# A four-layer graph network's dense aggregations: row operands in two scaled fp16 parts instead of three bf16 parts

## The chip, the cores and the metric

The kernel runs on one core of a Trainium2 chip. The metric is the device time of one execution in microseconds, lower is better. A core has five engines that run their own instruction streams and meet through semaphores: TensorE (matmuls; PE in the views, its weight loads PEld), VectorE (DVE), ScalarE (ACT), GpSimd (POOL) and SyncE (SP), which here only issues DMAs. Matmul results land in PSUM, eight banks of 512 fp32 values on each of 128 partitions; everything else is in SBUF.

## The reference

Four layers, each a graph layer and a feed-forward layer, over 3125 nodes of 256 features; every sublayer gets the layer norm of x. The edges are 25000 random pairs in both directions and the self loops, 53125 in all. The parts that the change touches are the graph layers of the third and the fourth layer:

```python
# third layer
x = x + _L2_gnn_ref(_layernorm(x, axis=-1), edge_index, L2_gnn_W, L2_gnn_b)
# fourth layer: twice, from sources to targets (mean) and back (mean)
def _hconv(x, W, b, src, dst, n):
    xt = x @ W
    ones = jnp.ones(src.shape, xt.dtype)
    D = jax.ops.segment_sum(ones, src, num_segments=n)
    B = jax.ops.segment_sum(ones, dst, num_segments=n)
    Dinv = jnp.where(D > 0, 1.0 / D, 0.0)
    Binv = jnp.where(B > 0, 1.0 / B, 0.0)
    m = jax.ops.segment_sum(xt[src], dst, num_segments=n) * Binv[:, None]
    out = jax.ops.segment_sum(m[dst], src, num_segments=n) * Dinv[:, None]
    return out + b
h = _prelu(_hconv(x, W1, b1, src, dst, n), a)
h = _hconv(h, W2, b2, src, dst, n) + x
return _prelu(h, a)
```

The third layer's graph part multiplies the nodes by a weight matrix, adds a bias and sums the rows of each node's neighbours.

## The kernel before

The nodes are held as 25 tiles of 128 rows (`NT`), x in SBUF for the whole program. The program is a row of stages; between stages stands a barrier of all engines, and inside a stage each engine has its own program, written out by hand with semaphores.

Early stages sort the edges and count them into cells: a cell is a 128x128 fp16 matrix that says how many edges lead from one tile of nodes to another. The 625 cells (25 x 25), and 27 more for cells that overflow (`SPILL`), lie in device memory, one copy by source (`cells_src`) and one by destination (`cells_dst`). A sum over neighbours is then a dense product: for each of the 25 output tiles, 25 blocks times the 25 row tiles.

An fp16 cell is exact, but the row operand is fp32. It is written as three bf16 parts, high, mid and low (`parts`, columns `X_HIGH`, `X_MID`, `X_LOW`; a column of ones behind the high part counts the edges), and each block is multiplied with each part into the same PSUM bank:

```python
for n, (a, w) in enumerate(((X_HIGH, D + 1), (X_MID, D), (X_LOW, D))):
    mm = pe.matmul(out[:, 0:w], lhs, parts[:, ds(t, 1), a:a + w], start=(n == 0 and last in (0, 2)),
                   stop=(n == 2 and last in (1, 2)))
```

**Norm product** (`norm_product` with `parts`), before each sum: for each tile, VectorE normalizes it (`normalize`, L727; in the last of the three, `hyper`, it computes bias and PReLU of the sums instead, L505 to L510), TensorE transposes it (`turn`, L622), ScalarE copies the transpose out of PSUM (`take`, L660), TensorE multiplies it with the weight (`product`, L632; a bias at L635), and VectorE splits the product into the parts (`split`, called by `keep`, L543 to L549). VectorE's order is `normalize(t + 2)`, `keep(t)`; TensorE's is `turn(t + 1)`, `product(t)`.

**Dense aggregation** (`dense_aggregate`): it first takes the 27 spilled blocks, nine at a time, each with its own tile indices read from a table (L1397 adds each to `acc`), then the 25 rows of 25 blocks (L1346 multiplies, L1403 adds the row to `acc`). `po` holds up to four products in four banks. TensorE may begin product n when VectorE has added product n - 4 (n - 2 in the flipped stage). SyncE loads block rows three deep. `finish` is what VectorE does with a finished row: `add_to_x` (L2251) in the third layer, `means_finish` (L1423 on) for a mean, which also splits it for the next sum, or nothing. The first of the five dense stages (`flipped`) also transposes each block on TensorE into four banks `pturn` (L1354), copies them on ScalarE (L1385) and stores them as `cells_dst` (L1330).

The order of the stages is: product with bias, flipped dense stage, the third layer's feed-forward; product, dense with means, dense; product with `hyper`, dense with means, dense; `hyper_to_x`.

## Time and profile before

| | before |
|---|---|
| median of 3 runs | 5746.9 us (5744.76 to 5748.81) |
| the profiled execution's own time | 5744.84 us |
| its span, first to last instruction | 5743.0 us |
| mean granted clock of TensorE | 0.785 of 2.4 GHz |
| busy: TensorE, its weight loads | 4107.4 us (72%), 3224.1 us (56%) |
| busy: VectorE, ScalarE, GpSimd | 2296.5 us (40%), 1324.4 us (23%), 1726.6 us (30%) |

Where the stages of the change lie in the span, by windows cut near their barriers:

| stage | from, to (us) | TensorE busy | VectorE busy | clock |
|---|---|---|---|---|
| product with bias | 3395, 3496 | 87.67 | 56.33 | 0.50 |
| flipped dense | 3496, 3776 | 263.11 | 41.98 | 0.97 |
| product, last layer, first | 4245, 4350 | 68.06 | 59.05 | 0.77 |
| dense with means | 4350, 4597 | 226.93 | 83.66 | 0.95 |
| dense | 4597, 4836 | 226.57 | 27.52 | 0.95 |
| product with `hyper` | 4836, 4935 | 59.60 | 69.12 | 0.53 |
| dense with means | 4935, 5175 | 224.59 | 80.28 | 0.97 |
| dense | 5175, 5414 | 225.85 | 27.53 | 0.96 |

The clock is a share of 2.4 GHz and has two levels, 0.5 and 1; a value between is a mean over the window. An engine's busy time is the union of its instructions. Matmuls overlap in the trace (a 257-column one is shown as about 273 ns and a new one begins sooner), so their pitch is read from how many fit into a time. In a timeline row, what stands in brackets is the idle time ahead of the instruction and what ended it; "issue" names no other engine.

### The profile page before, as it was taken

What the parts mean: (1) busy time and instruction counts of PE and PEld (TensorE: products, weight loads), DVE (VectorE), ACT (ScalarE), POOL (GpSimd) and SP (SyncE); (2) the same over time, 40 slices, a digit from 0 to 9 for tenths busy, and PEclk for the clock granted to TensorE, in tenths of its full rate; (3) what the DMA queues carried; (4) which work ended last, traced back from release to release, by engine and by line L of the source; (5) the groups of instructions that cost most, each with busy time, mean ns of one, the idle gap of its engine ahead of it and who ended that gap; (6) DMA issues with size and microseconds to landing.
All of it is one profiled execution on the core that took longest, in us unless ns stands there. A gap on an engine that the chain in (4) does not pass through costs nothing. (4 is left out here: it accounts for less than half of the span.)

```text
span 5743.0 us, 86065 instructions
## 1 busy us (share of the span) xinstructions
PE 4107.4 (72%) x25940; PEld 3224.1 (56%) x25942; DVE 2296.5 (40%) x7185; ACT 1324.4 (23%) x3345; POOL 1726.6 (30%) x1821
## 2 busy tenths in 40 slices
PE   5400366653999974436665898979987998798688
PEld 2300244431888532225544766868866877587677
DVE  6900355565211129955554133032234312531263
ACT  0000445520222324443332322322220000000022
POOL 4777667625777100027774000000000000000010
PEclk6555577775899985558776887979998998799879
DMA  2000333321000222223332003510001221122100
GB/s 94 7 3 3 91 97 98 98 46 33 4 3 3 90 103 54 55 67 104 104 104 61 11 2 101 170 60 0 0 2 64 87 97 57 64 87 93 59 27 22
DMA packets 282829, 333.90 MB, mean 58 GB/s; under 512 B 221408, under 2 KB 231350, under 8 KB 281072
## 3 DMA queue, kind: packets, MB, share of 16 engines
q1 hardware_dynamic: 212976, 211.26, 11.6%
q0 software_dynamic: 69632, 119.86, 8.2%
q8 instruction: 118, 1.93, 0.1%
q14 instruction: 103, 0.84, 0.1%
HBM read 251.36 MB, written 79.59 MB: 58 GB/s over the span
## 5 line engine op out<-in xcount | busy, mean ns | idle before, releaser
L614 POOL COPY y<-tile 128x256 f32 (+1 forms) x75 | 29.9, 400 | 2386.3 <-DVE tile L727 2386.3
L817 POOL DMA_INDIRECT rows<-table,meta_src x440 | 419.3, 953 | 778.3 <-PEq L886 644.5
L1346 PE MATMUL po<-parts,block 128*128 128x256 bf16 (+1 forms) x5625 | 630.7, 273 | 0.3
L1346 PEld LDWEIGHTS po<-parts,block 128*128 128x128 f16 x5625 | 547.6, 98 | 77.4 <-issue 0.6
L1913 PEld LDWEIGHTS ph<-yT,w 128*128 128x128 f32 x4048 | 488.7, 193 | 42.8 <-issue 33.7
L413 POOL DMA_INDIRECT slots_src<-meta_dst,row_src x440 | 433.8, 986 | 260.5 <-issue 133.8
L1913 PE MATMUL ph<-yT,w 128*128 (+1 forms) x4048 | 503.9, 278 | 9.1 <-ACTq L1944 4.9
L817 POOL DMA_INDIRECT rows<-table,meta_dst x440 | 419.1, 952 | 187.8 <-PE pacc L1530 89.8
L413 POOL DMA_INDIRECT slots_dst<-pay,row_dst x416 | 404.6, 973 | 186.8 <-issue 126.5
L1960 ACT ACTIVATE h<-ph,b 128x128 f32<-128x128 f32 x1000 | 284.9, 368 | 705.1 <-PE pm L1918 611.4
L880 PE MATMUL pacc<-rows,oh 128*128 128x256 f32 x880 | 298.6, 492 | 175.4 <-DMA rows<-table,meta_src 161.3
L1346 PE MATMUL po<-means,block 128*128 128x256 bf16 (+1 forms) x3750 | 418.7, 273 | 0.1
L632 PE MATMUL acc<-w,yt 128*128 128x256 f32 (+5 forms) x1200 | 413.5, 483 | 4.1 <-ACT yt L660 3.1
L1403 DVE TENSOR_TENSOR acc<-acc,po 128x257 f32<-128x257 f32 x125 | 53.0, 424 | 878.2 <-PE po L1346 878.2
L1530 PE MATMUL pacc<-rows,oh 128*128 128x260 f32 x880 | 314.3, 504 | 119.7 <-DVE acc L1663 67.0
L1933 PE MATMUL po<-w,hm 128*128 128x256 f32 x1600 | 398.9, 392 | 1.0 <-DVE hm L1991 1.0
L1346 PEld LDWEIGHTS po<-means,block 128*128 128x128 f16 x3750 | 366.3, 98 | 52.5 <-issue 0.5
L1991 DVE TENSOR_TENSOR hm<-h,pm 128x512 f32<-128x512 f32 x200 | 137.6, 688 | 632.5 <-ACT h L1960 632.5
L632 PEld LDWEIGHTS acc<-w,yt 128*128 128x128 f32 x1200 | 280.3, 275 | 91.7 <-issue 74.1
L622 PE MATMUL pst<-const,tile 128*128 128x128 f32 x450 | 140.6, 416 | 264.0 <-DVE tile L727 227.6
L880 PEld LDWEIGHTS pacc<-rows,oh 128*128 128x128 f32 x880 | 201.0, 244 | 228.8 <-issue 177.9
L1268 PE MATMUL pcells<-shot,dhot 128*128 128x128 bf16 x1072 | 160.7, 286 | 222.5 <-ACTq L1284 151.6
(385 smaller groups left out, 5922.1 us busy)
## 6 DMA issues: line engine op xcount, KB each, us to landing
block<-cells_src SPq DMA_DIRECT2D x75, 800.0 KB, 4.3
block<-cells_dst SPq DMA_DIRECT2D x50, 800.0 KB, 4.3
table<-row SPq DMA_DIRECT2D x25, 896.0 KB, 3.6
cells_src<-stage SPq DMA_DIRECT2D x652, 32.0 KB, 1.5
cells_dst<-turned SPq DMA_DIRECT2D x25, 800.0 KB, 5.2
w<-in_f_w SPq DMA_DIRECT2D x4, 2048.0 KB, 9.8
rows<-table,meta_dst POOLq DMA_INDIRECT x440
slots_src<-meta_dst,row_src POOLq DMA_INDIRECT x440, 2.1
```

Source lines behind the costliest of these rows:

```text
L413: pool.indirect_dma_start(out=S.slots, out_offset=bass.IndirectOffsetOnAxis(ap=S.row[:, c:c + 1], axis=0), in_=pay[:, c, :], in_offset=Non ...
L622: mm = pe.transpose(pst[:, h, c, :], tile[h][:, 0, c * P:(c + 1) * P], k.ident)
L632: mm = pe.matmul(into, yt[h][:, c, :], w[:, c, part], start=(c == 0), stop=(c == KC - 1 and bias is None))
L817: pool.indirect_dma_start(out=rows[:, slot, :], out_offset=None, in_=table, in_offset=bass.IndirectOffsetOnAxis(ap=idx[:, n, field:field + ...
L880: pe.matmul(pacc[:, n % 4, 0:D], oh[h][:, j, :], rows[:, n, :], start=True, stop=True).then_inc(rdone, 1)
L1268: pe.matmul(pc[:, ds(at[j], 1), :], dhot[:, n % RING, :], shot[:, n % RING, :], start=False, stop=True, skip_group_check=True).then_inc(do ...
L1346: mm = pe.matmul(out[:, 0:w], lhs, parts[:, ds(t, 1), a:a + w], start=(n == 0 and last in (0, 2)), stop=(n == 2 and last in (1, 2)))
L1530: pe.matmul(pacc[:, n % 4, 0:TW], oh[h][:, j, :], rows[:, n, :], start=True, stop=True).then_inc(rdone, 1)
L1913: mm = pe.matmul(ph[g % 2][:, j, :], w1[:, c, n * P:(n + 1) * P], k.yT[:, c, ds(t * P, P)], start=(c == 0), stop=(c == KC - 1))
L1933: mm = pe.matmul(po[:, q, 0:D], hm[g % 2][:, j, :], w2[:, g * G + j, :], start=(g == 0 and j == 0), stop=False)
L1960: mm = act.activation(h[g % 2][:, j, :], ph[g % 2][:, j, :], func, bias=b1[:, g * G + j:g * G + j + 1])
L1991: dve.tensor_tensor(hm[g % 2][:], h[g % 2][:], pm[g % 2][:], ALU.mult).then_inc(gated, 1)
```

## The change

The row operand is now two fp16 parts: the high part is the value times a power of two (`scale_up`), rounded to fp16; the low part is what is left, times 2048 (`LOW_UP`). The two parts are summed into two PSUM banks, so `po` takes two banks a product, all eight in a plain stage. VectorE adds the low bank times 1/2048 to `acc`, then the high bank. The inverse scale is applied when a sum is used (`add_to_x`, `Hyper`). Half of the splitting in the norm product goes to ScalarE. A new function `part_scales` in the first phase computes the three scales from the weights: column norms by a product with ones, their maximum, a bound on the product, and its power of two.

```diff
-X_HIGH, X_MID, X_LOW, X_END = 0, D + 2, 2 * D + 2, 3 * D + 2
+X_HIGH, X_LOW, X_END = 0, D + 2, 2 * D + 2
+LOW_UP = 2048.0
+TOP_EXP = 14
...
     def start(self, dve):
         inverse_counts(dve, self.rc[:], self.sums)
+        dve.tensor_scalar(self.rc[:], self.rc[:], self.down, None, ALU.mult)
+        dve.drain()
         dve.wait_ge(self.loaded, 32)
...
-def split(dve, parts, t, value, rest):
-    high, mid, low = (parts[:, ds(t, 1), o:o + D] for o in (X_HIGH, X_MID, X_LOW))
-    dve.tensor_copy(high, value)
-    dve.drain()
-    dve.tensor_tensor(rest, value, high, ALU.subtract)
-    dve.drain()
-    dve.tensor_copy(mid, rest)
-    dve.drain()
-    dve.tensor_tensor(low, rest, mid, ALU.subtract)
-    return dve.drain()
...
+def part_scales(k, ctx, A, S):
...
+    def sync(sp):
+        for i, name in enumerate(NAMES):
+            sp.dma_start(w[:, i, :, :], A[name]).then_inc(loaded, 16)
+        sp.dma_start(bias[:, 0, :], A["g2_b"].broadcast_to([P, D])).then_inc(loaded, 16)
+        sp.dma_start(bias[:, 1, :], A["g3_b1"]).then_inc(loaded, 16)
+        sp.dma_start(slope[:], A["g3_a"]).then_inc(loaded, 16)
+
+    def vector(dve):
+        dve.wait_ge(loaded, 96)
+        dve.tensor_tensor(w[:], w[:], w[:], ALU.mult)
+        dve.tensor_tensor(bias[:], bias[:], bias[:], ALU.mult)
+        dve.tensor_tensor(slope[:], slope[:], slope[:], ALU.mult)
+        dve.drain().then_inc(squared, 1)
+        dve.tensor_reduce(most[:, 3:5], bias[:], AX.X, ALU.max)
+        dve.wait_ge(summed, 1)
+        for i in range(3):
+            dve.tensor_reduce(most[:, i:i + 1], pn[:, i, 0:D], AX.X, ALU.max)
+        dve.drain().then_inc(ready, 1)
+        dve.wait_ge(rooted, 1)
...
+    def tensor(pe):
+        pe.wait_ge(squared, 1)
+        for i in range(3):
+            for c in range(KC):
+                mm = pe.matmul(pn[:, i, 0:D], k.ones, w[:, i, c, :], start=(c == 0), stop=(c == KC - 1))
+        mm.then_inc(summed, 1)
...
 def norm_product(k, ctx, weights, bias, width, y=False, yT=False, out=None, table=None, attention=None,
-                 hyper=None, parts=None):
+                 hyper=None, parts=None, up=None):
...
+        def lower(t, h):
+            act.wait_ge(kept, t + 1 + banks)
+            act.activation(parts[:, ds(t, 1), X_LOW:X_END], rest[h][:], ACT.Copy, scale=LOW_UP).then_inc(lowered, 1)
+        if parts is not None:
+            act.sem_inc(lowered, 2)
+            take(0, 0)
+            take(1, 1)
+            lower(0, 0)
+            with act.Fori(0, (NT - 3) // 2) as i:
+                for q in (1, 2):
+                    take(i * 2 + q + 1, (q + 1) % 2)
+                    lower(i * 2 + q, q % 2)
...
                 dve.wait_ge(prod, t + 1 + ahead)
-                split(dve, parts, t, acc[:, h:h + 1, 0:D], rest[h][:]).then_inc(kept, 1)
+                dve.wait_ge(lowered, t + 1)
+                high = parts[:, ds(t, 1), X_HIGH:D]
+                dve.tensor_scalar(high, acc[:, h:h + 1, 0:D], up, None, ALU.mult)
+                dve.drain()
+                dve.scalar_tensor_tensor(out=rest[h][:], in0=acc[:, h:h + 1, 0:D], scalar=up, in1=high,
+                                         op0=ALU.mult, op1=ALU.subtract).then_inc(kept, 1)
                 return
...
-    po = ps("po", [P, OUT, 512])
+    po = ps("po", [P, OUT, 2, 512])
...
-            for n, (a, w) in enumerate(((X_HIGH, D + 1), (X_MID, D), (X_LOW, D))):
-                mm = pe.matmul(out[:, 0:w], lhs, parts[:, ds(t, 1), a:a + w], start=(n == 0 and last in (0, 2)),
-                               stop=(n == 2 and last in (1, 2)))
+            for n, (a, w) in enumerate(((X_HIGH, D + 1), (X_LOW, D))):
+                mm = pe.matmul(out[:, n, 0:w], lhs, parts[:, ds(t, 1), a:a + w], start=last in (0, 2), stop=last in (1, 2))
...
+        def add(n, into):
+            dve.wait_ge(summed, n + 1)
+            dve.scalar_tensor_tensor(out=into[:, :, 0:D], in0=po[:, n % OUT, 1:2, 0:D], scalar=1.0 / LOW_UP,
+                                     in1=into[:, :, 0:D], op0=ALU.mult, op1=ALU.add)
+            dve.drain()
+            dve.tensor_tensor(into[:, :, 0:D + 1], into[:, :, 0:D + 1], po[:, n % OUT, 0:1, 0:D + 1], ALU.add)
+            dve.drain().then_inc(kept, 1)
...
-        dve.tensor_scalar(mean[h][:], sums[:, :, 0:D], count[h][:, :, 0], None, ALU.mult)
-        dve.drain()
-        split(dve, parts, t, mean[h][:], rest[h][:])
+        dve.tensor_scalar(high, sums[:, :, 0:D], rate, None, ALU.mult)
+        dve.drain()
+        dve.scalar_tensor_tensor(out=rest[h][:], in0=sums[:, :, 0:D], scalar=rate, in1=high,
+                                 op0=ALU.mult, op1=ALU.subtract)
+        dve.drain()
+        dve.tensor_scalar(parts[:, t:t + 1, X_LOW:X_END], rest[h][:], LOW_UP, None, ALU.mult)
...
-                dve.tensor_tensor(k.x[:, t:t + 1, :], k.x[:, t:t + 1, :], sums[:, :, 0:D], ALU.add)
+                dve.scalar_tensor_tensor(out=k.x[:, t:t + 1, :], in0=sums[:, :, 0:D], scalar=scales.down[:, 0:1],
+                                         in1=k.x[:, t:t + 1, :], op0=ALU.mult, op1=ALU.add)
```

In the order of VectorE's instructions, a group of nine spilled blocks in the flipped dense stage stood so before (the last two blocks of a group and the load of the next group's indices; ISA is an instruction that computes an address):

```order
L1397 ISA
L1397 TENSOR_TENSOR acc<-acc,po 128x257
L799 TENSOR_LOAD spill
L1397 ISA
L1397 TENSOR_TENSOR acc<-acc,po 128x257
```

and so in the change:

```order
L1483 ISA
L1483 SCALAR_TENSOR_TENSOR acc<-po,acc 128x256
L1486 TENSOR_TENSOR acc<-acc,po 128x257
L889 TENSOR_LOAD spill
L1483 ISA
```

Each block has a second add; the address is computed once for both.

VectorE's loop of the biased norm product, one tile, before (`tile` is the normalized tile, `acc` the product in PSUM):

```order
L727 ISA x2
L727 TENSOR_SCALAR tile_32449<-x,aggr,rstd 128x256
L543 ISA
L543 COPY parts<-acc 128x256
L545 TENSOR_TENSOR rest_32449<-acc,parts 128x256
L547 ISA
L547 COPY parts<-rest_32449 128x256
L549 ISA
L549 TENSOR_TENSOR parts<-rest_32449,parts 128x256
```

and in the change:

```order
L812 ISA x2
L812 TENSOR_SCALAR tile_32503<-x,aggr,rstd 128x256
L821 ISA
L821 TENSOR_SCALAR parts<-acc,scale_up 128x256
L823 SCALAR_TENSOR_TENSOR rest_32503<-acc,scale_up,parts 128x256
```

Two instructions and two address computations of a tile are gone from VectorE; the scaling of `rest` into the low part stands on ScalarE (L732), behind the next tile's `yt`.

## Rows read from the trace of the kernel before

**Rows 1.** windows, three stages: busy us (x) by engine, clock, DMA share, GB/s

```profile
4637.00:4837.00 200.00, 198.07 (x1779) 173.38 (x1776) 10.38 (x27) 0.00 (x0) 0.00 (x0) 1.00 0.28 90
3535.00:3765.00 230.00, 230.00 (x2361) 205.67 (x2359) 19.85 (x47) 72.46 (x96) 0.00 (x0) 1.00 0.57 164
3400.00:3490.00 90.00, 87.66 (x200) 49.87 (x200) 48.77 (x126) 9.81 (x26) 0.00 (x0) 0.50 0.00 0
```

**Rows 2.** tile po, 4637 to 4837: ns min/median/max, first and last start

```profile
L1346 PE MATMUL po<-means,block x1779: 269/273/276, 4636.8 to 4834.8; 128*128 128x257 bf16 x198
...
L1403 DVE TENSOR_TENSOR acc<-acc,po x24: 423/424/426, 4643.0 to 4835.1; 128x257 f32<-128x257 f32 x24
```

**Rows 3.** timeline, start of a plain dense stage: start us, us, engine

```profile
4605.78 0.42 DVE L1397 TENSOR_TENSOR acc<-acc,po 128x257 f32 x1 [0.22 <-issue]
...
4606.43 0.42 DVE L1397 TENSOR_TENSOR acc<-acc,po 128x257 f32 x1 [0.23 <-issue]
...
4613.08 0.42 DVE L1397 TENSOR_TENSOR acc<-acc,po 128x257 f32 x1 [2.32 <-PE po L1346]
...
4625.28 24.91 PE L1346 MATMUL po<-means,block 128*128 128x257 bf16 x215
...
4634.63 0.42 DVE L1403 TENSOR_TENSOR acc<-acc,po 128x257 f32<-128x257 f32 x1 [7.61 <-PE po L1346]
```

**Rows 4.** timeline, norm product with bias, two turns

```profile
3472.89 0.69 PE L622 MATMUL pst<-const,tile 128*128 128x128 f32 x2
...
3476.37 0.69 PE L622 MATMUL pst<-const,tile 128*128 128x128 f32 x2
```

**Rows 5.** timeline, last layer's first norm product

```profile
4328.02 0.41 DVE L727 TENSOR_SCALAR tile<-x,aggr,rstd 128x256 f32 x1 [0.51 <-issue]
4328.35 0.42 DVE L543 CAST parts<-acc 128x256 f32 x1
...
4329.90 0.43 DVE L549 TENSOR_TENSOR parts<-rest,parts 128x256 f32 x1 [0.17 <-issue]
...
4333.65 0.41 DVE L727 TENSOR_SCALAR tile<-x,aggr,rstd 128x256 f32 x1 [0.50 <-issue]
...
4334.12 0.69 PE L622 MATMUL pst<-const,tile 128*128 128x128 f32 x2 [1.46 <-DVE tile L727]
...
4334.60 1.92 PE L632 MATMUL acc<-w,yt 128*128 128x256 f32 x4
...
4337.03 0.41 DVE L727 TENSOR_SCALAR tile<-x,aggr,rstd 128x256 f32 x1 [1.07 <-issue]
```

**Rows 6.** timeline, last layer's second norm product, VectorE

```profile
4891.79 0.48 DVE L505 SCALAR_TENSOR_TENSOR tile<-acc,rc,bias 128x256 f32<-128x256 f32 x1 [0.34 <-issue]
...
4892.78 0.42 DVE L510 SCALAR_TENSOR_TENSOR tile<-tile,low 128x256 f32<-128x256 f32 x1
...
4906.71 0.48 DVE L505 SCALAR_TENSOR_TENSOR tile<-acc,rc,bias 128x256 f32<-128x256 f32 x1 [0.34 <-issue]
```

**Rows 7.** timeline, one row of a dense stage with means

```profile
4584.67 0.42 DVE L1403 TENSOR_TENSOR acc<-acc,po 128x257 f32<-128x257 f32 x1 [5.25 <-PE po L1346]
...
4585.68 0.35 DVE L1427 TENSOR_SCALAR mean<-acc,count 128x256 f32<-128x256 f32 x1
...
4587.35 0.42 DVE L549 TENSOR_TENSOR means<-mrest,means 128x256 bf16<-128x256 f32 x1
```

**Rows 8.** page, DMA issues: count, KB each, median us to landing

```profile
block<-cells_src SPq DMA_DIRECT2D x75, 800.0 KB, 4.3
...
cells_dst<-turned SPq DMA_DIRECT2D x25, 800.0 KB, 5.2
```

**Rows 9.** timeline, SP's queue in the flipped dense stage

```profile
3544.09 0.33 SPq L1334 DMA_DIRECT2D block<-cells_src  x1
...
3553.84 0.33 SPq L1334 DMA_DIRECT2D block<-cells_src  x1
```

**Rows 10.** timeline, VectorE ahead of the attention stage

```profile
608.80 0.21 DVE L1682 COPY rest<-ad 128x100 f32<-128x100 f32 x1 [309.37 <-PEq L124]
```

More of the change, by code:

```diff
@@ new lines, in part_scales, with scalar @@
+def part_scales(k, ctx, A, S):
+    sb, ps = tensors(k.nc, ctx)
+    NAMES = ("g2_w", "g3_w1", "g3_w2")
+    w = sb("sw", [P, len(NAMES), KC, D])
+    bias = sb("sbias", [P, 2, D])
+    slope = sb("sslope", [P, 1])
+    most = sb("smost", [P, 5])
+    bound = sb("sbound", [P, 3])
+    field = sb("sfield", [P, 3], I32)
+    pn = ps("pnorm", [P, 3, 512])
+    loaded = k.dma_sem("scales_loaded")
+    squared, summed, ready, rooted = (k.sem(f"scales_{n}") for n in ("squared", "summed", "ready", "rooted"))
+    def sync(sp):
[16 more added lines that the diff above has]
+        dve.wait_ge(rooted, 1)
+        dve.tensor_scalar(slope[:], slope[:], 1.0, None, ALU.max)
+        dve.tensor_scalar(most[:, 0:3], most[:, 0:3], 16.2, None, ALU.mult)
+        dve.drain()
+        dve.tensor_tensor(bound[:, 0:1], most[:, 0:1], most[:, 3:4], ALU.add)
+        dve.tensor_copy(bound[:, 1:2], most[:, 1:2])
+        dve.tensor_tensor(bound[:, 2:3], most[:, 1:2], most[:, 4:5], ALU.add)
+        dve.drain()
+        dve.scalar_tensor_tensor(out=bound[:, 2:3], in0=bound[:, 2:3], scalar=slope[:], in1=most[:, 2:3],
+                                 op0=ALU.mult, op1=ALU.mult)
+        dve.drain()
+        dve.tensor_scalar(bound[:], bound[:], 1.0e-20, 1.0e20, ALU.max, ALU.min)
+        dve.drain()
+        dve.tensor_scalar(field[:], bound[:].bitcast(I32), 0x7f800000, None, ALU.bitwise_and)
+        dve.drain()
+        dve.tensor_scalar(S.down[:], field[:].bitcast(F32), 2.0 ** -TOP_EXP, None, ALU.mult)
+        dve.tensor_scalar(field[:], field[:], -1.0, float(254 << 23), ALU.mult, ALU.add)
+        dve.drain()
+        dve.tensor_scalar(S.up[:], field[:].bitcast(F32), 2.0 ** TOP_EXP, None, ALU.mult)
+    def tensor(pe):
[4 more added lines that the diff above has]
+        mm.then_inc(summed, 1)
+    def scalar(act):
+        act.wait_ge(ready, 1)
+        act.activation(slope[:], slope[:], ACT.Sqrt)
+        act.activation(most[:], most[:], ACT.Sqrt)
+        act.drain().then_inc(rooted, 1)
+    return {"sync": sync, "vector": vector, "tensor": tensor, "scalar": scalar}
@@ L1372, in tensor @@
             for s in range(NT):
-                mm = product(po[:, n % OUT, :], block[t % DEEP][:, s, :], s, 0 if s == 0 else 1 if s == NT - 1 else 3)
+                mm = product(po[:, n % OUT, :, :], block[t % DEEP][:, s, :], s, 0 if s == 0 else 1 if s == NT - 1 else 3)
             mm.then_inc(summed, 1)
@@ L1415, in means_finish @@
     count = [sb(f"count{h}", [P, 1, 1]) for h in range(2)]
-    mean = [sb(f"mean{h}", [P, 1, D]) for h in range(2)]
     rest = [sb(f"mrest{h}", [P, 1, D]) for h in range(2)]
@@ L2154, in build @@
         spill = sb("spill", [1, 2, 32], I32)
+        scales = Scales(k, ctx)
         graph = ctx.enter_context(ExitStack())
@@ L2273, in build @@
             acc = psb("acc", [P, NT, TW])
-            parts, means = (psb(n, [P, NT, X_END], BF16) for n in ("parts", "means"))
+            parts, means = (psb(n, [P, NT, X_END], F16) for n in ("parts", "means"))
             for last in range(2):
@@ L2277, in build @@
                     if last:
-                        run(k, norm_product(k, c, A["g3_w2"], None, D, parts=parts, hyper=(acc, "g3_b1", A)))
+                        run(k, norm_product(k, c, A["g3_w2"], None, D, parts=parts, up=scales.up[:, 2:3],
+                                            hyper=(acc, "g3_b1", A, scales.down[:, 1:2])))
                     else:
-                        run(k, norm_product(k, c, A["g3_w1"], None, D, y=True, parts=parts))
+                        run(k, norm_product(k, c, A["g3_w1"], None, D, y=True, parts=parts, up=scales.up[:, 1:2]))
                 with ExitStack() as c:
@@ L2285, in build @@
             with ExitStack() as c:
-                run(k, hyper_to_x(k, c, A, acc, "g3_b2"))
+                run(k, hyper_to_x(k, c, A, acc, "g3_b2", scales.down[:, 2:3]))
         with ExitStack() as part:
```

45 lines of the change are left out of this document (26 added, 19 removed).

## The prediction, made before the changed kernel was run

> **What bounds the kernel now.** The chain that ended last is no help here: the program is a row of stages with a barrier between them, and that chain reaches back only over the last one. So I read the stages one by one: first the busy times of each engine in a table of windows, then the time order inside one stage of each kind.
>
> The change touches eight stages: three norm products (`norm_product` with `parts`: second graph layer, then the two weights of the last graph layer) and five dense aggregations, one after the first product and two after each of the others. In the dense stages TensorE is busy nearly all the time [rows 1]: in a plain one 198.07 of the 200 us from 4637 on, in the flipped one (which also transposes every block and stores it) 230.00 of the 230 us from 3535 on, both at a granted clock of 1.00, its upper level, 2.4 GHz. Its only customer, VectorE's add at L1403, runs 24 times between 4643.0 and 4835.1 us [rows 2], and VectorE is busy for 10.38 of those 200 us: it waits for TensorE. So one row of blocks takes (4835.1 - 4643.0) / 23 = 8.352 us. It holds 75 matmuls (25 blocks, three parts each), 111.4 ns a piece; the weight loads, busy for 173.38 us, lie beside them. The plain dense stage is bound by the number of matmuls and by nothing else.
>
> At the start of a dense stage it is different. The 27 spilled blocks are summed one at a time, and there VectorE sets the pace: an add of 0.42 us every 0.65 us (4605.78, 4606.43), in groups of nine, with a gap of 2.32 us at each new group (ahead of 4613.08) while the indices are loaded [rows 3]. The full rows begin at 4625.28 us, when 24 of the 27 adds are done; TensorE waits there for VectorE.
>
> The norm products have two kinds of bounds. The one with a bias (second layer) is TensorE's: turn to turn 3.48 us (3472.89 to 3476.37), at the lower clock level, 0.50, with TensorE busy for 87.66 of 90 us [rows 1, 4]. The other two are VectorE's: TensorE waits for `tile` (1.46 us at 4334.12) [rows 5].
>
> **The change part by part.** *Two matmuls in place of three.* 25 matmuls of 111.4 ns go from each of 25 rows in 5 stages: 2.784 x 125 = **-348.0 us**. The new operands are again 257 and 256 columns of a 16-bit type against the same fp16 blocks, so I keep the 111.4 ns. A new row takes 50 x 0.1114 = 5.57 us (flipped: plus the transposes). What else must fit into it? VectorE's work for a row with means (`means_finish`) now ends 3.10 us after the add began (4584.67 to 4587.77) [rows 7]. It loses the split, all that follows the scaling at L1427 (4586.03 to 4587.77, 1.74 us), and gains one more add, one scaled difference and one scaling, 0.42 + 0.48 + 0.35 us with gaps of 0.08 us: about 2.9 us, under 5.57. A load of a block row, 4.3 us to landing [rows 8], is issued two rows ahead, 11 us: hidden. Flipped stage: the period is 9.75 us (SP's loads at 3544.09 and 3553.84) [rows 9], so the 25 transposes cost 1.40 us and the new period is 6.97 us. ScalarE's copies, 72.46 us in 230 us of 24 rows, are 3 us a row and fit. The DMA share there is 0.57 [rows 1], 5.6 us of queue time in each period of 9.75: of 6.97 us it would be 0.80. It fits, with less room; see the rivals.
>
> *Spilled blocks.* Each add becomes two, a scaled one (PSUM and acc) and the old one, with a drain between. Price of the new one: L510, the same form with a constant scalar on 256 columns, 0.42 us [rows 6], plus a gap of 0.08: +0.50 us. The order shows no further index instruction before the second add, so the other 0.23 us of the period stay. VectorE paces this part, so all of it is on the path until the full rows begin: 24 x 0.50 = 12.0 us in each of four plain stages. In the flipped one 26 adds lie ahead of the first row, +13, and the 25 transposes that are issued ahead of the wait now hide in it, 1.4 to 2.5 us: +10.5. Sum **+58.5 us** (upper bound: 0.65 a piece, as if the second add paid the whole period over again, +76).
>
> *The start of the rows.* TensorE has less to do in the longer start (two matmuls every 1.15 us), so it comes to the first rows at the lower clock for longer. Before, the first row took 4634.63 - 4625.28 = 9.35 us in place of 8.35, so nearly all of it was at the upper clock [rows 3]. A row of the new kind wholly at the lower one costs 5.57 us more. I take half of that, 3 us a stage: **+15 us** (bounds 0 and +30).
>
> *Norm products.* The split of a product into parts occupies VectorE from L543's start to L549's end, 4328.35 to 4330.33 = 1.98 us [rows 5]. Now it is a scaled copy from PSUM and a scaled difference; the scaling of the rest goes to ScalarE, which is busy for only 9.81 us of 90 in such a stage [rows 1]. The nearest rows for the copy: 0.42 us for a cast from PSUM (L543), 0.35 us for a scaling from SBUF (L1427) [rows 7]; I take the PSUM row. The difference: 0.48 us, L505 with a pointer scalar [rows 6]. With one gap that is 0.98 us, so VectorE is freed of 1.00 us a tile. By the SBUF row it would be 1.07, 2 us more over a stage. (The Trainium skill, VectorE: DVE Perf Modes, Why PSUM operands drop a tier, says that an operand in PSUM takes the faster mode from fp32 work; by that rule the value is the PSUM row's and the trace's pair of 0.42 and 0.35 agrees with it.)
> - Last product (`hyper`): four tiles from 4891.79 to 4906.71, 3.73 us each. 1.00 less is 2.73 [rows 6], above what TensorE needs at the lower clock: a turn, 0.48 us (4334.12 to 4334.60), and a product, 1.92, are 2.40, or some 2.3 with the next turn begun before the product's end [rows 5]. 25 x 1.00 = **-25**.
> - First product of the last layer: of four periods three are 2.81 us (4328.02 to 4333.65 is two) and one is 3.38 (4333.65 to 4337.03, the loop's branch) [rows 5], 2.95 on average. VectorE would come to 1.95, but TensorE at the lower clock needs 2.3 to 2.4; I take 2.2: 24 x 0.75 = **-18** (bounds -13 and -24).
> - With bias: TensorE's stream is unchanged, and it is what bounds the stage; only the last split is shorter: **-1**.
> - ScalarE's new place in the loop (`lower(t)` between two `take`): product, copy, difference, lower, take and next product make 1.92 + 0.98 + 2 x 0.38 and some 0.4 of hand-overs, 4.1 us over two tiles: 2.05, hidden under 2.2 and 2.73.
>
> *Scales.* `part_scales` adds to the first phase 6 loads, 18 VectorE instructions (one of 1536 elements, six times 0.42 us at most, the others 0.5 at most with their gaps), 6 matmuls like the four of 1.92 us and 2 square roots: some 15 us in a row. Ahead of the attention stage VectorE stands idle for 309.37 us, while GpSimd's scatter ends [rows 10]: **0**. Were that cover gone, +15. One small multiplication at each start of `Hyper` and the end of each dense stage (one add more, -0.3 to +0.5): 0 within 2 us.
>
> **Sum**, against the profiled execution's own 5744.84 us (span 5743.0; the median of the runs, 5746.9, is 2 us above): -348.0 + 58.5 + 15 - 44 = -318.5, so **5426 us**.
>
> **The rivals.**
> 1. *As forecast*, chance 0.80; its own range 5400 (no clock cost, best first product: -21) to 5465 (spilled adds at 0.65 and a whole slow row: +33).
> 2. *The flipped stage becomes bound by its transfers.* If load (4.3 us) and store (5.2 us) [rows 8] did not overlap, a row would take 9.5 us, 2.5 more than 6.97, over 24 rows +61: 5487. For it: 0.80 of the queues' time. Against: they overlap now, at a share of 0.57. Chance 0.08.
> 3. *More is gained*: the product with bias rises to the upper clock, because TensorE never waits there; turn and product would halve to about 2.1 us, -35 us: 5391. Against: it is saturated now too and stays at 0.50. Chance 0.05.
> 4. *The other side: the dense rows fall to the lower clock* (0.50). Then 50 matmuls take 50 x 0.2227 = 11.1 us against 8.35 now: +2.78 x 125 = +348 in place of -348, 6122 us. The point from which it decides: the other terms sum to +29.5, so the kernel is slower once a matmul costs over (9375 x 0.1114 - 29.5) / 6250 = 0.162 us on the mean. Against: the clock is 1.00 in the dense stretches [rows 1], TensorE's queue is as full as before, and in the flipped stage it already changes bank between transposes and products at no visible cost (1.40 us for 25 transposes is 56 ns each). Chance 0.04. The Trainium skill (TensorE: Matmul & The Clock Gate, A second HAM failure mode: psum-queue depth-cycling) tells of a kernel whose matmuls cycled through PSUM banks and whose clock swung between its levels; by that rule this rival is likelier than I put it, since `po` now takes two banks a product, but the flipped stage, which cycles through `pturn` and `po`, shows 1.00.
> The remaining 0.03 is for what I don't see, such as a price of changing banks from one matmul to the next.
>
> **How the numbers follow.** Predicted: 5426. The range goes from rival 3 (5385, with a little of the first product) to rival 2 (5490) and leaves out rival 4 and the rest. 0.2% (11 us) is about what a measurement here can tell from no change. All cases but rival 4 and part of the rest are faster: 0.94 faster, 0.01 same, 0.05 slower.
>
> **What the changed profile would show.** Plain rows with 5.57 us between the first adds, 50 matmuls of 111 ns; 6.97 in the flipped stage with a DMA share near 0.8; spilled adds 1.15 us apart; the first full row later and partly at the lower clock; norm tiles 2.7 and about 2.2 us apart and 3.48 still with bias; VectorE idle for some 295 us before the attention stage. Wrong would be: a matmul pitch above 111 ns, idle time of TensorE ahead of a row, or waits of VectorE for ScalarE's `lower`.

## The result and the profile after

| | before | after |
|---|---|---|
| median, runs of the comparison | 5747.85 us, 4 runs (5744.76 to 5749.23) | 5408.06 us, 4 runs (5405.07 to 5410.27) |
| ratio, 95% interval | | 0.9409 [0.9393, 0.9425] |
| profiled execution: own time, span | 5744.84, 5743.0 us | 5410.27, 5408.5 us |
| mean granted clock | 0.785 | 0.771 |

The kernel is 5.9% faster: 339.8 us by the medians, 334.5 us by the two spans. The first lines of the page of the changed kernel:

```profile
span 5408.5 us, 79532 instructions
## 1 busy us (share of the span) xinstructions
PE 3726.3 (69%) x22692; PEld 2887.5 (53%) x22694; DVE 2333.1 (43%) x7215; ACT 1352.6 (25%) x3422; POOL 1733.2 (32%) x1821
```

TensorE is busy for 381.1 us less. These sums don't say where the time went, so the two traces were cut into stages. The mark of a stage is VectorE's first memset behind the barrier (`parts` in a norm product, `acc` in a dense stage, `yT` behind the flipped one); the stage runs to the next such mark, and the last dense stage to VectorE's first instruction of `hyper_to_x`. For the product with bias the two marks are

```profile
3397.24 0.10 DVE L799 MEMSET parts<- 128x50 f16 x1 [1.68 <-PEq L126]
...
3500.34 5.47 DVE L1478 MEMSET acc<- 128x6500 f32 x1 [3.37 <-issue]
```

| stage, us by marks | before | after | difference | forecast |
|---|---|---|---|---|
| all ahead of the first changed stage | 3390.8 | 3397.2 | +6.5 | 0 |
| product with bias | 104.1 | 103.1 | -1.0 | -1 |
| flipped dense | 276.0 | 219.5 | -56.4 | -56.1 |
| product, last layer, first | 87.4 | 59.7 | -27.8 | -18 |
| dense with means, dense | 241.2, 238.1 | 185.7, 181.8 | -55.5, -56.4 | -54.6 each |
| product with `hyper` | 98.9 | 68.3 | -30.5 | -25 |
| dense with means, dense | 241.2, 237.3 | 184.6, 181.3 | -56.6, -56.0 | -54.6 each |
| all else | | | -0.8 | 0 |

The forecast of a dense stage is 69.6 us less for its matmuls, 12 (10.5) more for spilled adds and 3 more for the clock.

Windows of the changed kernel: us; busy us (x) of TensorE, its weight loads, VectorE, ScalarE, GpSimd; clock, DMA share, GB/s. In order: the product with bias, flipped rows, the last layer's first product, spilled blocks, plain rows, the product with `hyper`.

```profile
3412.00:3495.00 83.00, 83.00 (x191) 47.47 (x191) 30.72 (x70) 17.24 (x47) 0.00 (x0) 0.50 0.00 0
3543.00:3718.00 175.00, 173.28 (x1852) 155.55 (x1850) 33.35 (x75) 74.03 (x99) 0.00 (x0) 1.00 0.79 221
4231.00:4276.00 45.00, 34.92 (x147) 22.67 (x146) 31.53 (x73) 18.16 (x50) 9.25 (x23) 0.98 0.00 0
4468.00:4502.00 34.00, 15.44 (x54) 5.95 (x54) 21.68 (x49) 0.00 (x0) 0.00 (x0) 0.50 0.13 55
4517.00:4643.00 126.00, 126.00 (x1133) 110.32 (x1132) 18.67 (x44) 0.00 (x0) 0.00 (x0) 1.00 0.42 137
4655.00:4710.00 55.00, 34.80 (x141) 22.59 (x140) 47.45 (x115) 17.23 (x47) 0.00 (x0) 0.92 0.00 0
```

The dense rows are as before [rows 1]: TensorE is busy for 126.00 of 126 us in the plain ones and for 173.28 of 175 us in the flipped ones, at 1.00. The norm products are not: two of three have risen to 0.98 and 0.92, and the one with bias stays at 0.50 with TensorE busy all the time. The same two stages in the kernel before:

```profile
4282.00:4348.00 66.00, 43.60 (x138) 28.18 (x136) 41.58 (x110) 9.18 (x24) 8.84 (x23) 0.71 0.00 0
4841.00:4929.00 88.00, 57.80 (x147) 36.72 (x148) 64.77 (x166) 9.58 (x25) 0.00 (x0) 0.50 0.00 0
```

The rows themselves, by tile `po` (ns min/median/max, first and last start):

```profile
L1436 PE MATMUL po<-means,block x1138: 270/273/276, 4516.8 to 4643.5; 128*128 128x257 f16 x190
...
L1483 DVE SCALAR_TENSOR_TENSOR acc<-po,acc x23: 423/425/426, 4521.2 to 4643.9; 128x256 f32<-128x256 f32 x23
L1486 DVE TENSOR_TENSOR acc<-acc,po x23: 423/424/425, 4521.7 to 4644.4; 128x257 f32<-128x257 f32 x23
```

22 periods from 4521.2 to 4643.9 are 5.577 us each, 111.5 ns a matmul, against 111.4 before [rows 2]. Spilled blocks, and the first full row behind them (timeline; VectorE's first add before and after, then the rest after):

```profile
4605.13 0.42 DVE L1397 TENSOR_TENSOR acc<-acc,po 128x257 f32 x1 [1.07 <-PE po L1346]
```

```profile
4470.72 0.42 DVE L1483 SCALAR_TENSOR_TENSOR acc<-po,acc 128x256 f32 x1 [1.07 <-PE po L1436]
...
4477.70 0.42 DVE L1483 SCALAR_TENSOR_TENSOR acc<-po,acc 128x256 f32 x1 [0.23 <-issue]
4478.20 0.42 DVE L1486 TENSOR_TENSOR acc<-acc,po 128x257 f32 x1
4478.85 0.43 DVE L1483 SCALAR_TENSOR_TENSOR acc<-po,acc 128x256 f32 x1 [0.23 <-issue]
...
4495.68 0.42 DVE L1483 SCALAR_TENSOR_TENSOR acc<-po,acc 128x256 f32 x1 [2.32 <-issue]
...
4502.53 1.87 PE L1436 MATMUL po<-means,block 128*128 128x257 f16 x8 [0.55 <-DVEq L1487]
...
4510.10 0.42 DVE L1483 SCALAR_TENSOR_TENSOR acc<-po,acc 128x256 f32<-128x256 f32 x1 [4.29 <-PE po L1436]
```

One block now takes 1.15 us against 0.65 [rows 3]. The first row starts 31.8 us behind the first add (4470.72 to 4502.53), before 20.15 us (4605.13 to 4625.28): +11.6. Flipped stage, one row (SyncE's queue):

```profile
3556.08 0.33 SPq L1424 DMA_DIRECT2D block<-cells_src  x1
3559.69 0.38 SPq L1420 DMA_DIRECT2D cells_dst<-turned  x1
3563.05 0.33 SPq L1424 DMA_DIRECT2D block<-cells_src  x1
```

6.97 us a row. Norm products, VectorE: two tiles of the one with `hyper`, where L823 and the next tile's L510 follow without a pause:

```profile
4672.24 0.48 DVE L823 SCALAR_TENSOR_TENSOR rest<-acc,scale_up,parts 128x256 f32<-128x256 f32 x1
4672.64 0.47 DVE L510 SCALAR_TENSOR_TENSOR tile<-acc,rc,bias 128x256 f32<-128x256 f32 x1
4673.19 0.35 DVE L513 TENSOR_SCALAR low<-tile,slope 128x256 f32<-128x256 f32 x1
4673.63 0.42 DVE L515 SCALAR_TENSOR_TENSOR tile<-tile,low 128x256 f32<-128x256 f32 x1
4673.97 0.48 DVE L821 TENSOR_SCALAR parts<-acc,scale_up 128x256 f32 x1
...
4679.69 0.48 DVE L510 SCALAR_TENSOR_TENSOR tile<-acc,rc,bias 128x256 f32<-128x256 f32 x1
```

Three tiles from 4672.64 to 4679.69: 2.35 us each, before 3.73 [rows 6].

### The profile page after: what moved, and what is told of

Its sections match the earlier page's. It is cut to its first block and busy times, and to the rows that moved or that the text cites. A ratio compares the mean times of both kernels' runs of the same rounds, so it can differ in the third digit from the quotient of the medians.

```text
span 5408.5 us, 79532 instructions
## 1 busy us (share of the span) xinstructions
PE 3726.3 (69%) x22692; PEld 2887.5 (53%) x22694; DVE 2333.1 (43%) x7215; ACT 1352.6 (25%) x3422; POOL 1733.2 (32%) x1821
## 5 line engine op out<-in xcount | busy, mean ns | idle before, releaser
L1436 PE MATMUL po<-parts,block 128*128 128x257 f16 (+1 forms) x3750 | 426.2, 274 | 1.1 <-DVEq L1487 1.1
L1436 PEld LDWEIGHTS po<-parts,block 128*128 128x128 f16 x3750 | 366.9, 98 | 54.9 <-issue 1.8
L700 PE MATMUL acc<-w,yt 128*128 128x256 f32 (+5 forms) x1200 | 388.3, 459 | 6.5 <-ACT yt L728 4.9
L1483 DVE SCALAR_TENSOR_TENSOR acc<-po,acc 128x256 f32 (+1 forms) x260 | 110.4, 425 | 565.5 <-PE po L1436 519.5
L2024 PEld LDWEIGHTS po<-w,hm 128*128 128x128 f32 x1600 | 287.5, 189 | 52.0 <-DVE hm L2082 0.3
L700 PEld LDWEIGHTS acc<-w,yt 128*128 128x128 f32 x1200 | 263.3, 259 | 93.2 <-issue 76.6
L1039 DVE TENSOR_TENSOR acc<-acc,pacc 128x256 f32 x440 | 185.3, 421 | 275.8 <-PE pacc L970 235.9
```

Source lines behind the costliest of these rows:

```text
L700: mm = pe.matmul(into, yt[h][:, c, :], w[:, c, part], start=(c == 0), stop=(c == KC - 1 and bias is None))
L1039: dve.tensor_tensor(acc[:, ds(bs[j], 1), 0:D], acc[:, ds(bs[j], 1), 0:D], pacc[:, n % 4:n % 4 + 1, 0:D], ALU.add).then_inc(added, 1)
L1436: mm = pe.matmul(out[:, n, 0:w], lhs, parts[:, ds(t, 1), a:a + w], start=last in (0, 2), stop=last in (1, 2))
L2024: mm = pe.matmul(po[:, q, 0:D], hm[g % 2][:, j, :], w2[:, g * G + j, :], start=(g == 0 and j == 0), stop=False)
```

## The experiments

Each kernel ran in turns with the kernel before on its chip, whose median was 5741.7 us in the first group (four kernels), 5743.98 in the second (four) and 5742.18 in the third (three). So kernels are compared by their ratio to it; 0.001 is 5.7 us. Stage times are from the profiled execution by the marks above.

**1. The kernel before, without its third matmul.** It leaves out the product with the low bf16 part; splitting, bank and adds stay.

```diff
-            for n, (a, w) in enumerate(((X_HIGH, D + 1), (X_MID, D), (X_LOW, D))):
+            for n, (a, w) in enumerate(((X_HIGH, D + 1), (X_MID, D))):
```

> The kernel before, without the matmul of the low bf16 part (the sums then lack the low parts); one PSUM bank, the old split and the single add stay. Theory (the dense rows cost 111.4 ns per matmul whatever their type or bank): row pitch 5.57 us, 25 x 25 x 5 matmuls less, -348, spilled adds still 0.65 us apart, first rows a little longer at the lower clock (+5 in all): 5405 us, as fast as the change although it keeps the slow split and has no second add. Rival (part of the gain comes from fp16 or from the two banks): pitch above 5.6 us and a time over 5430.

Measured: 5390.99 us, ratio 0.9388 [0.9373, 0.9404]. A dense stage with means goes from 241.2 to 171.7 us, the one behind it from 238.1 to 167.1: 0.111 and 0.114 us for each of the 625 matmuls; the norm products stay (104.1, 87.4, 98.9). The count of matmuls alone is worth what its term of the sum says.

**2. The changed kernel with three matmuls.** The low part is multiplied twice, so it counts double in the output.

```diff
-            for n, (a, w) in enumerate(((X_HIGH, D + 1), (X_LOW, D))):
-                mm = pe.matmul(out[:, n, 0:w], lhs, parts[:, ds(t, 1), a:a + w], start=last in (0, 2), stop=last in (1, 2))
+            for n, (a, w) in enumerate(((X_HIGH, D + 1), (X_LOW, D), (X_LOW, D))):
+                mm = pe.matmul(out[:, min(n, 1), 0:w], lhs, parts[:, ds(t, 1), a:a + w],
+                               start=(n < 2 and last in (0, 2)), stop=(n != 1 and last in (1, 2)))
```

> The changed kernel with the low part multiplied twice into its bank (the low part then counts double in the sums): 75 matmuls a row again. Theory: row pitch 8.35 us again, +348 us, 5756 us: all that the change does beside the count of matmuls then costs 8 us against before (spilled adds +57, first rows +6, norm products -59, the rest +6). Rival (a change of bank has a price): the third matmul, which stays in its bank, costs under 105 ns, pitch under 8.2 us and a time under 5735.

Measured: 5741.47 us, ratio 1.0 [0.9991, 1.001]. One row, on VectorE:

```profile
4647.46 0.42 DVE L1484 SCALAR_TENSOR_TENSOR acc<-po,acc 128x256 f32<-128x256 f32 x1 [7.37 <-PE po L1436]
4655.76 0.42 DVE L1484 SCALAR_TENSOR_TENSOR acc<-po,acc 128x256 f32<-128x256 f32 x1 [7.37 <-PE po L1436]
```

8.30 us for 75 matmuls, 111 ns, against 8.35 before: the format, the second bank and the second add cost a row nothing. The whole gain is the third matmul; the rest of the change (spilled adds, split, scales) cancels out: by the marks of the first three dense stages +11.9, +11.5 and +11.2 us each, against -59 in the norm products. The forecast of this run, 5756 us, was 15 us too high: it counted the 6 us by which the changed kernel's profile comes late to its first changed stage (here it begins at 3389.0 us, 1.8 earlier than before), and it put the row at 8.35 us, which is 6 us more over 125 rows.

**3. Both fp16 parts in one bank.** Without the factor 2048 the parts add up in one bank, and VectorE adds once. (The low part is then stored unscaled, so it is rounded otherwise.)

```diff
-LOW_UP = 2048.0
+LOW_UP = 1.0
...
-    po = ps("po", [P, OUT, 2, 512])
+    po = ps("po", [P, OUT, 512])
...
-            dve.scalar_tensor_tensor(out=into[:, :, 0:D], in0=po[:, n % OUT, 1:2, 0:D], scalar=1.0 / LOW_UP,
-                                     in1=into[:, :, 0:D], op0=ALU.mult, op1=ALU.add)
-            dve.drain()
```

> The changed kernel with the low fp16 part not scaled up (factor 1) and both parts summed in one PSUM bank, so that VectorE adds once; all else as in the change. Theory (the second add is on the path only while the spilled blocks are summed): spilled adds 0.65 us apart, each dense stage 11 to 12 us shorter, -57 us: 5351 us; row pitch stays 5.57 us. Rival (the second add is hidden): 5408 us. Rival (two banks by turns cost time): pitch below 5.5 us and below 5335 us.

Measured: 5339.48 us, ratio 0.9301 [0.9285, 0.9316]; again, in the second group, 5337.78 us, 0.9293 [0.928, 0.9306]:

> The kernel one_bank once more, to stand on the same chip as the next one: ratio 0.930 to the kernel before.

The adds of the spilled blocks are 0.65 us apart again:

```profile
4440.18 0.42 DVE L1484 TENSOR_TENSOR acc<-acc,po 128x257 f32 x1 [0.23 <-issue]
4440.83 0.42 DVE L1484 TENSOR_TENSOR acc<-acc,po 128x257 f32 x1 [0.23 <-issue]
4443.58 0.42 DVE L1484 TENSOR_TENSOR acc<-acc,po 128x257 f32 x1 [2.33 <-PE po L1436]
```

and the five dense stages are 11.6 to 13.8 us shorter (flipped 219.5 to 207.1, dense with means 185.7 to 172.0, dense 181.8 to 168.2). The pitch of the rows is 5.57 us as in the change, so two banks by turns cost a row nothing; the first row takes 6.57 us in place of 7.57. The second bank cost 1.1% of the kernel, all but that 1 us a stage of it ahead of the rows.

**4. A drain at the end of each split.** In the kernel before, `split` ended with a drain ahead of its signal; the changed one has none there.

```diff
-                                         op0=ALU.mult, op1=ALU.subtract).then_inc(kept, 1)
+                                         op0=ALU.mult, op1=ALU.subtract)
+                dve.drain().then_inc(kept, 1)
```

> The changed kernel with one drain put back at the end of each tile's work in the norm product, which the change had dropped. The two norm products of the last layer came out 15 us shorter than forecast. Theory (the drain makes the next tile's address computations wait; without it they lie under the instruction): 0.3 to 0.4 us a tile in the two products that VectorE paces, +15 to +20 us: 5425 us, and nothing in the product with bias. Rival (the surplus is TensorE's higher clock in these stages): under +5 us, 5410 us.

Measured: 5419.23 us, ratio 0.9437 [0.9421, 0.9453], 0.0028 more than the change. The first product goes from 59.7 to 66.2 us, the one with `hyper` from 68.3 to 77.5, the one with bias stays. VectorE, and windows in the stage with `hyper` and in the first product:

```profile
4689.57 0.48 DVE L823 SCALAR_TENSOR_TENSOR rest<-acc,scale_up,parts 128x256 f32<-128x256 f32 x1
4690.40 0.48 DVE L510 SCALAR_TENSOR_TENSOR tile<-acc,rc,bias 128x256 f32<-128x256 f32 x1 [0.34 <-issue]
```

```profile
4655.00:4718.00 63.00, 42.78 (x140) 28.02 (x138) 48.18 (x112) 16.10 (x44) 0.00 (x0) 0.74 0.00 0
4231.00:4269.00 38.00, 25.00 (x115) 16.30 (x114) 24.58 (x57) 13.90 (x39) 7.61 (x19) 1.00 0.00 0
```

The pause of 0.34 us is back, as before [rows 6]: the next instruction begins 0.83 us behind L823's start in place of 0.40. The next instruction waits for the drain, and the clock is at 0.74 on the mean where the changed kernel shows 0.92. The lower clock is not what costs the time, though. In the first product it is at 1.00 with the drain too, and the stage is 6.6 us longer all the same. In the stage with `hyper` VectorE's waits from 4656 to 4716 us (us in total, times, longest) are

```profile
DVE tile L510 <- issue: 8.7, 21, 0.7
DVE parts L821 <- PE acc L700: 1.2, 1, 1.2
```

It waits for TensorE once, 1.2 us, and pauses 21 times ahead of a tile's first instruction, 8.7 us, which the changed kernel does once from 4655 to 4710 us, 0.3 us. So VectorE sets the pace here, and the pauses make it slower.

**5. The scaling of the low part back on VectorE.**

```diff
-        def lower(t, h):
-            act.wait_ge(kept, t + 1 + banks)
-            act.activation(parts[:, ds(t, 1), X_LOW:X_END], rest[h][:], ACT.Copy, scale=LOW_UP).then_inc(lowered, 1)
...
+                dve.drain()
+                dve.tensor_scalar(parts[:, ds(t, 1), X_LOW:X_END], rest[h][:], LOW_UP, None, ALU.mult)
```

> The changed kernel with the scaling of the low part in the norm product on VectorE again in place of ScalarE. Theory (VectorE paces the last product of the last layer, so its work counts in full): +0.35 us of work, two gaps and a second address computation, 0.5 us a tile: that stage +12, the first product of that layer +8 (it also loses the wait behind ScalarE), the one with bias, which TensorE paces, 0: ratio to the kernel before 0.944 to 0.945, 5425 us. Rival (TensorE's and ScalarE's hand-overs pace these stages since the change): under +5 us, ratio 0.941.

Measured: 5426.55 us, ratio 0.9446 [0.9431, 0.946], 0.0037 more than the change. First product 69.2, with `hyper` 80.4, with bias 103.1 us: +9.6, +12.1 and 0. Moving that work to ScalarE, with the drain ahead of it, is worth 21 us.

**6. One bank, and the difference written straight to the low part**, without `rest` and ScalarE.

```diff
-                dve.scalar_tensor_tensor(out=rest[h][:], in0=acc[:, h:h + 1, 0:D], scalar=up, in1=high,
-                                         op0=ALU.mult, op1=ALU.subtract).then_inc(kept, 1)
+                dve.scalar_tensor_tensor(out=parts[:, ds(t, 1), X_LOW:X_END], in0=acc[:, h:h + 1, 0:D], scalar=up,
+                                         in1=high, op0=ALU.mult, op1=ALU.subtract).then_inc(kept, 1)
```

> one_bank, where VectorE writes the difference straight into the low fp16 part, in the norm product and for the means: no rest tile and no scaling, neither on ScalarE nor on VectorE. Theory (in the first product of the last layer VectorE waits for the product 0.4 to 0.7 us a tile, because take stands behind lower on ScalarE): up to 0.3 us a tile in that stage, 0 to 7 us less; the other stages as one_bank, since the means' split is hidden under the rows: ratio 0.929 to 0.930. Rival (ScalarE's part is hidden): the same as one_bank within 3 us.

Measured: 5336.65 us, ratio 0.9289 [0.9276, 0.9302], beside 0.9293 for one bank alone: no difference in the whole. By stages there is a small one: the first product falls from 60.4 to 57.0 us, while the one with `hyper` goes from 67.8 to 69.2 and the flipped stage from 207.1 to 208.6. In the first product with one bank VectorE waits for TensorE's product ten times from 4213 to 4248 us, 5.8 us in all, and TensorE for `yt`, which ScalarE takes behind `lower`; without `lower` VectorE waits so once from 4217 to 4249 us, 0.2 us. So ScalarE's part costs that stage some 3 us and shows in no other stage; why the other two are 1.4 and 1.5 us longer without it was not followed.

**7. Why the product with bias stays at the lower clock.** First without the bias (its matmuls and its effect on the output are left out):

```diff
-                run(k, norm_product(k, c, A["g2_w"], A["g2_b"], D, parts=parts, up=scales.up[:, 0:1]))
+                run(k, norm_product(k, c, A["g2_w"], None, D, parts=parts, up=scales.up[:, 0:1]))
```

> The changed kernel without the bias of the third layer's graph product (its two matmuls with one row are left out, the sums lack the bias). The stage is TensorE's at the lower clock, 103.1 us. Theory A (the clock stays at the lower level there): 1.15 us less a tile, 29 us less, stage 74 us, ratio 0.936. Theory B (the two one-row matmuls are what holds the clock down; without them it is granted the upper level, as in the last layer's products, 0.89 to 0.98): the stage comes to some 60 us like theirs, 43 us less, ratio 0.9335.

Measured: 5358.21 us, ratio 0.9326 [0.9312, 0.9341]; the stage takes 60.0 us in place of 103.1. This leaves two causes: the number of matmuls, or their form, since the bias matmul has one row of ones against one row of bias. So the same number of matmuls over 128 rows:

```diff
-    b = sb("b", [1, width]) if bias is not None else None
+    b = sb("b", [P, width]) if bias is not None else None
...
-            sp.dma_start(b[:], bias).then_inc(loaded, 16)
+            sp.dma_start(b[:], bias.broadcast_to([P, width])).then_inc(loaded, 16)
...
-                    mm = pe.matmul(into, k.ones[0:1, :], b[:, part], start=False, stop=True)
+                    mm = pe.matmul(into, k.ones, b[:, part], start=False, stop=True)
...
+            dve.tensor_scalar(b[:], b[:], 1.0 / P, None, ALU.mult)
```

> The changed kernel with one edit in the third layer's graph product: the bias, before a matmul over one row of ones and one row of bias, is now a matmul over all 128 rows (a full matrix of ones, and the bias divided by 128 on every row). The number of matmuls and their columns stay. Theory A: it is the one-row form that goes with the lower clock. Then the stage rises to the upper level as it did without the bias; with 25 more matmuls of 256 fp32 columns at that level it takes 60 to 71 us instead of 103, and the kernel 0.6 to 0.8 per cent less than the changed kernel: 5365 to 5375 us. Theory B: any further matmul in the stream that has no waiting does it (the stage has no idle time of TensorE either way). Then the stage stays at 103 us with a granted clock of 0.50 and the kernel at 5408.

Measured: 5367.59 us, ratio 0.9344 [0.9329, 0.936]; the stage takes 69.2 us. TensorE in the changed kernel (one row):

```profile
3474.15 1.22 PE L703 MATMUL acc<-b,const 1*128 1x256 f32 x2
3475.30 0.69 PE L690 MATMUL pst<-const,tile 128*128 128x128 f32 x2
```

and with 128 rows:

```profile
3413.99 0.59 PE L703 MATMUL acc<-b,const 128*128 128x256 f32 x2
...
3414.42 0.38 PE L690 MATMUL pst<-const,tile 128*128 128x128 f32 x2
```

Windows of the stage, of the changed kernel, without the bias, and with 128 rows:

```profile
3410.00:3490.00 80.00, 80.00 (x185) 45.95 (x185) 29.41 (x68) 16.14 (x44) 0.00 (x0) 0.50 0.00 0
```

```profile
3410.00:3440.00 30.00, 24.83 (x108) 15.86 (x107) 22.16 (x53) 13.26 (x36) 0.00 (x0) 1.00 0.00 0
```

```profile
3410.00:3450.00 40.00, 36.96 (x170) 26.88 (x169) 27.40 (x64) 15.44 (x42) 0.00 (x0) 1.00 0.00 0
```

The same instructions with the same columns, at 1.00 in place of 0.50, although the engine now pauses (36.96 of 40 us busy). In this stage it is the one-row form. The other kernels bear it out: the stage takes 102.8 to 104.1 us in all nine profiles with the one-row bias, and 56.6 to 69.2 us in the four without it.

One-row matmuls in the stream don't do it alone. The second layer's feed-forward, just ahead of this stage, and the last one have them too, with the same 256 columns (L2154: 40 of 963 matmuls from 3240 to 3380 us; L2031: 46 of 1148 from 5200 to 5380 us). In the changed kernel these windows are

```profile
3240.00:3380.00 140.00, 140.00 (x963) 118.61 (x962) 22.03 (x80) 51.35 (x184) 0.00 (x0) 1.00 0.00 0
5200.00:5380.00 180.00, 180.00 (x1148) 156.44 (x1147) 100.42 (x195) 61.47 (x207) 3.46 (x1) 1.00 0.00 0
```

In the product with bias they are 49 of 191. So one-row matmuls as such don't go with the lower clock. What else of this stream does was not tried, and no run varied their share.

**8. The bias behind the sum.** A sum over neighbours of (product + bias) is the sum of the products plus the bias times the number of neighbours, which stands in the count column. So the product has no bias, as in the first kernel of 7, and `add_to_x` adds it:

```diff
             def add_to_x(dve, t, sums):
+                dve.scalar_tensor_tensor(out=k.x[:, t:t + 1, :], in0=bias2[:], scalar=sums[:, :, D],
+                                         in1=k.x[:, t:t + 1, :], op0=ALU.mult, op1=ALU.add)
+                dve.drain()
```

> The changed kernel, with the bias of the third layer's graph product taken out of the product and added after the sum: each node gets the bias times its number of neighbours (the count column of the sums) in one more scaled add of VectorE, 25 times in the flipped dense stage. The result is the reference's. Theory: VectorE has room for it (its adds there need about 2 of 6.97 us a row), so the flipped stage stays at 219.5 us plus under 1 us at its end, and the product's stage falls from 103.1 to 60 us as in the run without the bias: 5360 us, ratio to the kernel before 0.933. Rival: what the missing bias gained came from the changed numbers behind it and not from the missing matmuls; then it stays at 5408.

Measured: 5361.15 us, ratio 0.9334 [0.9318, 0.9349]; product 59.9 us, flipped stage 220.7 us, 1.1 more. VectorE in one flipped row:

```profile
3645.25 0.42 DVE L1486 TENSOR_TENSOR acc<-acc,po 128x257 f32<-128x257 f32 x1
3645.79 0.48 DVE L2348 SCALAR_TENSOR_TENSOR x<-bias,acc,x 128x256 f32<-128x256 f32 x1
3646.35 0.48 DVE L2351 SCALAR_TENSOR_TENSOR x<-acc,scale_down,x 128x256 f32<-128x256 f32 x1
3651.72 0.42 DVE L1483 SCALAR_TENSOR_TENSOR acc<-po,acc 128x256 f32<-128x256 f32 x1 [4.88 <-PE po L1436]
```

VectorE still waits 4.88 us of 6.97 for TensorE, so the new instruction costs a row nothing; the stage is 1.1 us longer all the same.

**9. Both together**, the kernel of 6 with the edit of 8.

> The version with both parts in one PSUM bank and the difference written straight to the low part (5337, ratio 0.929), with the bias moved behind the sums as in the run beside it. If the two gains add up, 43 to 48 us less: 5290 to 5294 us, ratio 0.921 to 0.922. Rival: without ScalarE's part the product's stage is VectorE's at the upper clock too and gains less, some 35 us: 5302.

Measured: 5292.66 us, ratio 0.9216 [0.92, 0.9231]. Product 56.6, flipped stage 208.6 us. The gains add up; it is 2.1% under the change as it was made.

## Why the prediction was right, and where its terms were off

The forecast, 5426 us, was 18 us (0.3%) above the median, and its main mechanism is what ran. By the spans it was 16 us too high. The terms were further off than that: the dense stages came out 6.4 us and the norm products 15.3 us under their forecasts, and the changed kernel's profile reached the first changed stage 6.5 us late, which hid part of it. Point by point:

- *Two matmuls in place of three*, -348.0: right. 5.577 us a row in place of 8.352 is -2.775, over 125 rows -346.9; experiment 1 takes away the matmuls alone and finds 0.112 us each.
- *Spilled blocks*, +58.5: right. 1.15 us a block, the start 11.6 us longer (forecast 12.0); experiment 3 gives back 11.6 to 13.8 a stage.
- *The start of the rows*, +15: too high. The first row took 4510.10 - 4502.53 = 7.57 us in place of 5.57, so 2.0 us go to the lower clock. Before, it was 9.35 in place of 8.35 [rows 3]: 1.0. So +1.0 a stage, 5 in all, in place of the 3 that I took as half of a slow row.
- *Norm products*, -44: too small, the step that was most off; they gave -59.3. VectorE's new work was priced as two instructions and one gap, 0.42 + 0.48 + 0.08. The scaling from PSUM took 0.48, not 0.42, which alone would make it worse. What outweighs it is the drain at the end of the split, which was counted as nothing: the next tile's first instruction stood 0.34 us behind the split [rows 6], and now it begins 0.40 us behind L823's start, before L823's 0.48 us are over. With the drain put back (experiment 4) the two stages are 66.2 and 77.5 us, 21.2 and 21.3 less than before, where the forecast had 18 and 25. That the sum, 42.5 against 43, fits so well is in part luck; the drain is the other 15.8. In the first product the clock has a part too: VectorE came to 2.00 us a tile with the drain and to 1.72 without, both at 1.00, where I let TensorE need 2.2 at the lower level. In the stage with `hyper` it has none that shows: with the drain VectorE paced it at a granted clock of 0.74.
- *ScalarE's `lower` is hidden*: nearly. On VectorE it costs 21 us (experiment 5); without it the kernel gains nothing measurable (6), but the first product is 3.4 us shorter. There the tile came to 1.72 us, less than the 2.05 that I had worked out for ScalarE's loop at the lower clock.
- *Scales*, 0: VectorE's idle time ahead of the attention stage is 299.81 us, before 309.37 [rows 10].

```profile
610.92 0.21 DVE L1773 COPY rest<-ad 128x100 f32<-128x100 f32 x1 [299.81 <-PEq L126]
```

  This instruction begins 2.1 us later than before; in all eleven profiles with the scales it is 0.4 to 2.1 us. The +6.5 us ahead of the changed stages are not the scales' cost: in the ten other profiles of kernels that compute them the first changed stage began between 3388.1 and 3394.0 us, in seven of them earlier than in the kernel before (3390.79). What makes this differ from profile to profile was not found; the two of one kernel (experiment 3) lie 0.1 us apart.
- *Rival 2*, the flipped stage bound by its transfers, did not come: the DMA share is 0.79 as worked out, the store lands after 5.4 us in the median, and a row takes 6.97 us.
- *Rival 3*, the product with bias rising to the upper clock, did not come in the change. Its price was nearly right, 43 us by experiment 7 against my 35. The reason against it, that the stage "is saturated now too and stays at 0.50", was a fact without its cause; the cause is the one-row matmuls in this stream.
- *Rival 4*, the dense rows falling to the lower clock, did not come: 1.00 in plain and flipped rows. The Trainium skill (TensorE: Matmul & The Clock Gate, A second HAM failure mode: psum-queue depth-cycling) tells of a clock that swings where matmuls cycle through PSUM banks; this trace doesn't agree for alternating banks, at 111.5 ns a matmul. In that kernel TensorE paused between groups; here it has no pause.
- *The range*: its lower case was 5426 - 21, which is 5405 and not 5400, and its upper one 5426 + 33, 5459 and not 5465. Nothing hangs on it.

Left open: which property of the one-row matmul goes with the lower clock (rows of the weights, or rows of data), from how many rows on it is gone (only 1 and 128 were run), and how many such matmuls a stream bears: 40 of 963 left the clock at 1.00, 49 of 191 went with 0.50. Nor was it tried whether the upper clock would hold in the dense rows if TensorE paused between banks.

## What to carry to other kernels

Cut a stage-bound program by its barriers and price the change in each stage from the engine that is waited for: here the matmuls of a row, VectorE's adds in the 27 spilled blocks, VectorE's chain in the norm products. Where the bounding engine works through tiles one by one, count drains and the pauses behind them as instructions: a drain at a tile's end cost 0.26 to 0.37 us a tile. And where TensorE is busy all the time at the lower clock, look for matmuls over one row in its stream before taking the clock as given, above all where they are a large part of it. Here the bias could be added behind the sum for 1.1 us, and a matmul over 128 rows in its place brought the stage from 103.1 to 69.2 us.

## What the runs showed of the hardware that was not expected

- A stream of full-size fp32 matmuls with one-row bias matmuls between them (two of the eight matmul instructions of a tile, 49 of 191) stayed at a granted clock of 0.50 for 83 us with TensorE busy throughout. With the same matmuls over 128 rows it was at 1.00 from 3410 us on, and so with the bias gone. Where 40 of 963 had one row it was at 1.00 for 140 us. The Trainium skill (TensorE: Matmul & The Clock Gate, What's actually happening) has the clock rise under sustained activity; the trace of this stage doesn't agree, with TensorE busy for 83.00 of 83 us at 0.50.
- A stage that waits for VectorE changed its clock with VectorE's pace: 0.50 before and 0.92 after in the product with `hyper`, where VectorE's tile went from 3.73 to 2.35 us, and 0.74 at 2.7 to 3.0 us (experiment 4). In the last layer's first product it was 0.71 at 2.95 us a tile before and 1.00 at 2.00 us in experiment 4.
- A scaling by a pointer scalar out of PSUM took 0.48 us for 256 elements, where a cast out of PSUM took 0.42 [rows 5] and the same scaling in SBUF 0.35 [rows 7]. The Trainium skill (VectorE: DVE Perf Modes, Why PSUM operands drop a tier) agrees in direction, as both from PSUM take longer than from SBUF; it doesn't tell 0.48 from 0.42.
